# Fused cross-attention kernel on eight cores: first context range loaded ahead of the first pack, with new range order, three-pass projection, norms and gate rows

## The chip, the cores and the metric

The kernel runs on all eight cores of one Trainium2 chip. Each core works on four of the 32 batch rows and no core talks to another. The metric is the device time of the slowest core in microseconds. Smaller is better.

## What is computed

Two layers follow one another. The first attends from x over the context without a mask, gates the result and applies an RMS norm. The second is a layer norm, masked cross-attention with 16 heads, a residual, a second layer norm, and a feed-forward block with a residual.

```python
# layer 0: x (4 x 56 x 256 a core), memory = ctx (4 x 1500 x 128 a core)
memory_proj = einsum('bme,de->bmd', memory, W_mem)
attn = softmax(einsum('bnd,bmd->bnm', x, memory_proj) / sqrt(256))
memory_context = einsum('bnm,bmd->bnd', attn, memory_proj)
gate = sigmoid(concat([x, memory_context]) @ W_gate.T + b_gate)
x = rmsnorm(x + gate * memory_context) * norm_w
# layer 1: 16 heads of 64, media = ctx, masked
q = layernorm(x) @ Wq / 8;  k, v = split(media @ Wkv)
out = softmax(where(mask, q @ k.T, -max)) @ v
x = x + tanh(attn_gate) * (out @ Wo)
x = x + tanh(ff_gate) * (gelu(layernorm2(x) @ W1) @ W2)
```

## The kernel before

**Tiling.** The four batch rows of a core form two halves `h` of two rows each, padded to 64 query rows, so a half fills 128 partitions. Layer 0 goes over the 1500 keys in three ranges `c` of 500. Layer 1 goes over 28 tiles `n`: four batch rows times seven tiles of 128 (head, query) rows. In the usual case the mask leaves only the last 375 keys open to layer 1, and the tiles use those.

**Order of work.** Every engine runs a list of instructions written by hand, in order, and waits on semaphores. Loads are issued by SyncE (`load`) in one queue, in the order written. The names that matter here:

- Loads: `pack1` (x transposed and W_mem, 384 KB), `mrow` (mask rows), `load_ctx(0, c)` (context range c of half 0, 512 KB each), `pack2` (gate weights, 256 KB).
- TensorE start: `queries0` projects x, `turn(c)` transposes context range c into PSUM (`turned`), `gate_weights` multiplies W_mem with the gate weights, `scores0(0, (c,))` makes the scores of a range, `probs0_T` transposes the exponentials of a range, `contexts0(0, c)` multiplies them with the context, then `contexts0_T` and `projections0`.
- VectorE start: `any_attended` and `find_general` read the mask rows and set the flag for the usual or the general path, `turned_in(c)` copies the first batch row's turned range, `maximum0(0, c)` takes a range's row maximum. ScalarE copies the second batch row's turned range and runs `exp0_own(c)`, which needs the maximum.
- Steady loop `fast()`: at step n TensorE makes the scores of tile n+4 (`score_tile`, three passes of split float32r values), transposes tile n+1 (`probs_T`) and, at group ends, multiplies with the values (`attend`). VectorE runs `normalise` (L736), `probs_lo` (L742) and `masked` (L725); ScalarE runs `exp_tile` and `probs_hi`. The rest of layer 0 for half 1 and of layer 1 for half 0 is set into steps of this loop: `rows1(1)` at n = 3, `queries_lo(1, 0)` at n = 8, `attention_out(0, k)` at n = 20 and 22.
- `last_stage()`: what is left of `attention_out`, `values`, `hidden` and `feed_forward_out`.

## Time and profile before

| what | value |
|---|---|
| median of 3 runs | 121.87 us (121.76 to 122.12) |
| the profiled execution | 121.73 us |
| its span on the slowest core (core 7) | 119.9 us |
| spans of the eight cores | 118.2 to 119.9 us |
| TensorE, VectorE, ScalarE, GpSimd busy | 93%, 59%, 51%, 16% of the span |
| DMA moved | 12.03 MB |

The profiled execution takes 1.8 us more than its span, which goes from the first to the last instruction. Engines: PE is TensorE, DVE is VectorE, ACT is ScalarE, POOL is GpSimd, SP is SyncE. Busy times of PE are modelled ends of pipelined matmuls, so a busy PE can still be waiting between two of them.

### The profile page before, as it was taken

The page shows a single profiled execution, that of the slowest core. Times are in us where ns is not written, and L with a number is a line of the kernel's source. Part 1 is how long each engine was busy: PE and PEld are TensorE (multiplying, and loading weights), DVE is VectorE, ACT ScalarE, POOL GpSimd, SP SyncE. Part 2 cuts the span into 40 slices and gives each one's busy share as a digit, 9 for nine tenths or more (in the row PEclk, how much of TensorE's full clock was granted, in tenths as well). Part 3 has the DMA queues.
Part 4 walks back from the last instruction along what each step waited for, and adds up shares of the span by engine and source line. Part 5 has one row for each costly group of instructions (what it writes and reads, how often), then busy time and mean ns, then how long its engine had stood idle before and what let it go on. Part 6 is the DMA issues. An engine that isn't in the chain of part 4 may idle for free.

```text
span 119.9 us, 2322 instructions; the slowest of 8 cores (118.2 to 119.9 us)
## 1 busy us (share of the span) xinstructions
PE 111.6 (93%) x832; PEld 95.7 (80%) x832; DVE 71.0 (59%) x212; ACT 60.9 (51%) x153; POOL 19.6 (16%) x31
## 2 busy tenths in 40 slices
PE   6989799999999999799998999999999999997990
PEld 6854558448997778699988989999998897986980
DVE  0525367458087899987689899957869510033001
ACT  4001785124962956096696877669386521901210
POOL 3000052349970420500000000000002000020000
DMA  3799999999895000000460000000000000001001
GB/s 125 183 282 297 335 299 342 336 246 268 288 307 213 5 0 0 0 5 0 107 243 5 0 0 3 0 5 0 0 0 0 0 5 0 0 0 47 11 8 46
DMA packets 3346, 12.03 MB, mean 100 GB/s; under 512 B 381, under 2 KB 770, under 8 KB 2946
## 3 DMA queue, kind: packets, MB, share of 16 engines
q1 hardware_dynamic: 3320, 11.83, 32.0%
q8 instruction: 8, 0.13, 0.5%
q14 instruction: 8, 0.07, 0.2%
q10 hardware_dynamic: 10, 0.00, 0.0%
HBM read 11.57 MB, written 0.26 MB: 99 GB/s over the span
## 4 chain that ended last, share of the span: by engine, by line
PE 61%; DVE 19%; DMA 6%; issue 6%; ACT 3%; SPq 1%; POOL 1%; DVEq 1%; ACTq 0%; POOLq 0%
PE ps L1104 6%; PE ps L1013 6%; DMA pack<-in_gate_w 6%; PE ps L1112 6%; PE ps L1051 5%; PE ps L1088 4%; PE ps L1040 4%; PE ps L1064 3%; DVE ctxT L725 3%; PE ps L1080 3%; PE ps L1066 3%; PE ps L1065 3%; DVE q_lo L717 3%; PE ps L967 2%; PE ps L1042 2%
## 5 line engine op out<-in xcount | busy, mean ns | idle before, releaser
L452 ACT ACTIVATE ctxT<-ctxT,cmin 128x375 f32<-128x375 f32 x28 | 17.0, 607 | 5.2 <-DVE cmin L725 4.8
L742 DVE TENSOR_TENSOR pT_lo<-ps,pT_hi 125x384 fp32r<-125x384 f32 x28 | 15.5, 552 | 4.8 <-ACT pT_hi L459 4.6
L725 DVE CUSTOM_DVE_ANT_0 ctxT<-ps,mbias 128x375 f32<-128x375 f32 x28 | 15.1, 541 | 2.0 <-PE ps L1042 1.2
L459 ACT ACTIVATE pT_hi<-ps 125x384 fp32r<-125x384 f32 x28 | 13.6, 485 | 3.0 <-PE ps L1051 3.0
L1051 PE MATMUL ps<-ident,ctxT 128*125 128x128 f32 x84 | 13.8, 274 | 0.1
L1051 PEld LDWEIGHTS ps<-ident,ctxT 128*125 128x125 f32 x84 | 12.7, 186 | 0.8 <-DVE ctxT L736 0.7
L736 DVE TENSOR_SCALAR ctxT<-ctxT,rsum 128x375 f32<-128x375 f32 x28 | 12.6, 450 | 1.0
L1040 PE MATMUL ps<-cT_hi,q_hi 128*128 128x376 f32 x28 | 11.5, 412 | 0.8 <-DVE cmin L725 0.7
L1064 PE MATMUL ps<-pT_hi,cn_hi 125*128 125x256 f32 (+1 forms) x36 | 11.8, 328 | 0.0
L1065 PE MATMUL ps<-pT_lo,cn_hi 125*128 125x256 f32 (+1 forms) x36 | 10.8, 300 | 0.0
L1066 PE MATMUL ps<-pT_hi,cn_lo 125*128 125x256 f32 (+1 forms) x36 | 10.8, 300 | 0.0
L322 POOL TENSOR_SCALAR small<-mv 128x1 f32<-128x1 f32 x2 | 0.5, 228 | 55.4 <-DVE mv L690 55.4
L1042 PE MATMUL ps<-cT_hi,q_lo 128*128 128x376 f32 x28 | 9.3, 334 | 0.0
L1041 PE MATMUL ps<-cT_lo,q_hi 128*128 128x376 f32 x28 | 9.3, 333 | 0.0
L464 ACT ACTIVATE oT<-ps 128x256 f32<-128x256 f32 (+1 forms) x12 | 5.0, 419 | 8.3 <-PE ps L1066 8.2
L1104 PE MATMUL ps<-ffT,w_shared 128*128 128x112 f32 x64 | 7.8, 277 | 0.7 <-DVE ffT L705 0.7
L1104 PEld LDWEIGHTS ps<-ffT,w_shared 128*128 128x128 f32 x64 | 7.4, 192 | 1.1 <-issue 0.9
L1013 PE MATMUL ps<-lnT,w_shared 128*128 128x112 f32 x64 | 7.7, 276 | 0.2 <-ACT lnT L427 0.2
L1013 PEld LDWEIGHTS ps<-lnT,w_shared 128*128 128x128 f32 x64 | 7.4, 192 | 0.3 <-issue 0.3
L1088 PE MATMUL ps<-wo,vT 128*128 128x256 f32 x32 | 7.6, 380 | 0.0
L1112 PE MATMUL ps<-ctxT,vT 128*128 128x256 f32 x32 | 7.2, 380 | 0.0
L1064 PEld LDWEIGHTS ps<-pT_hi,cn_hi 125*128 125x128 f32 x36 | 6.8, 188 | 0.3 <-issue 0.2
(121 smaller groups left out, 207.8 us busy)
## 6 DMA issues: line engine op xcount, KB each, us to landing
ctx<-in_ctx SPq DMA_DIRECT2D x6, 512.0 KB, 14.4
ctxT<-in_ctxt SPq DMA_DIRECT2D x3, 500.0 KB, 12.9
w_shared<-in_wq SPq DMA_DIRECT2D x2, 512.0 KB, 15.1
wo<-in_wo SPq DMA_DIRECT2D x1, 1024.0 KB, 21.0
ctxT<-in_w SPq DMA_DIRECT2D x1, 1024.0 KB, 7.3
w_shared<-in_w SPq DMA_DIRECT2D x1, 1024.0 KB, 5.8
wkT<-in_wkt SPq DMA_DIRECT2D x1, 512.0 KB, 16.1
wv<-in_wv SPq DMA_DIRECT2D x1, 512.0 KB, 19.7
```

Source lines behind the costliest of these rows:

```text
L452: nc.scalar.activation(v, v, ACT.Exp, bias=cmin[:, n:n + 1], scale=-1.0, accum_out=sums[:, n:n + 1]).then_inc(a_exp, 1)
L459: nc.scalar.activation(pT_hi[0:KP, u % 2, :, cols], transposed(n), ACT.Copy).then_inc(a_pT, 1)
L725: v.tensor_tensor_reduce(out=sc[:, n % RING, :], in0=ps[:, SB[n % 2], ODD:ODD + CH], in1=mbias[:, b, :], scale=-1.0, scalar=-NEG, op0=ALU. ...
L742: v.tensor_tensor(pT_lo[0:KP, u % 2, :, cols], transposed(n), pT_hi[0:KP, u % 2, :, cols].bitcast(fp32), ALU.subtract).then_inc(v_pT, 1)
L1013: ins = mm(ps[:, QB[h][k], i * T:(i + 1) * T], wq[:, k, t, i * 128:(i + 1) * 128], lnT[:, t, :], start=(t == 0), stop=(t == DT - 1))
L1040: mm(bank, q_hi[:, b, cols], cT_hi[:, b, :], start=True, stop=False)
L1051: ins = tr(ps[0:KP, TBANK + n % TB, t * 128:(t + 1) * 128], sc[:, n % RING, t * KP:(t + 1) * KP], ident[:, :])
L1064: mm(ps[:, OB, 0:w], cn_hi[0:KP, b, t, :], hi, start=(t == 0), stop=False)
L1065: mm(ps[:, OB, 0:w], cn_hi[0:KP, b, t, :], lo, start=False, stop=False)
L1066: ins = mm(ps[:, OB, 0:w], cn_lo[0:KP, b, t, :], hi, start=False, stop=(t == KT - 1))
L1104: ins = mm(ps[:, W1B[h][k], i * T:(i + 1) * T], w1[:, t, f * 128:(f + 1) * 128], ffT[:, t, :], start=(t == 0), stop=(t == DT - 1))
L1112: ins = mm(ps[:, YB[h], 0:D], h1T[:, h, f].rearrange("p j s -> p (j s)"), w2[:, f, :], start=(f == 0), stop=(f == FT - 1))
```

## The change

Five things change together.

1. **Loads.** Context range 0 is loaded first, ahead of `pack1`, and range 1 ahead of `pack2`. TensorE turns range 0 ahead of `queries0`.
2. **Range order.** The start of layer 0 goes range by range: scores of range 1, then turning range 2, then scores of range 2. The turned range 2 has PSUM banks of its own. On VectorE the flag work (`any_attended`, `find_general`) stands behind `q0T` and ahead of the first maximum.
3. **Three passes.** `attention_out` (float32) becomes `attention_out_split`: values and output weights are each split into a float32r high and low part, and three float32r matmuls take the place of one float32 matmul. The splitting is four copies on ScalarE (`out_weights_hi`), four subtractions on GpSimd (`out_weights_lo`) at n = 6, 10, 14 and 16, and four subtractions of values on VectorE (`values_lo`).
4. **Norms.** The sum ahead of each power moves from GpSimd to VectorE, and the layer norm's rows are read tile by tile.
5. **Gate rows.** `gate_rows(1)` moves out of loop step 1 to the start, where fillers stood, and the gate bias becomes two float32r matmuls. `rows1(1)` and `queries1(1, k)` move one loop step back, `queries_lo(1, 0)` stands behind `masked` and in two steps, and the last stage is interleaved more finely.

```diff
-            return ps[:, 3 + j, 0:BANK0]
+            return ps[:, ((3, 4), (3, 4), (5, 6))[c][j], 0:BANK0]
...
+            load_ctx(0, 0)
             load(pack1[:, :], xt_wmem, pack1_in)
             load(mrow[:, :], mask, mrow_in)
-            load_ctx(0, 0)
+            load_ctx(0, 1)
             load(pack2[:, :], gate_w, pack2_in)
-            load_ctx(0, 1)
             load_ctx(0, 2)
...
                 g.tensor_scalar(w, ssq[:, h:h + 1], EPS1 / D, EPS1 * EPS0, ALU.mult, ALU.add).then_inc(p_w, 1)
-                pool.wait_ge(p_w, 4 * h + 1)
-                pool.wait_ge(v_bn, h + 1)
-                g.tensor_tensor(u, w, mv[:, h, 1:2], ALU.add).then_inc(p_w, 1)
-                pool.wait_ge(p_w, 4 * h + 2)
+                g.tensor_scalar(v, ssq[:, h:h + 1], 1.0 / D, EPS0, ALU.mult, ALU.add).then_inc(p_v, 1)
+                pool.wait_ge(v_u, h + 1)
                 g.tensor_tensor(r2, u, neg_half[:, :], ALU.pow).then_inc(p_r2, 1)
-                g.tensor_scalar(v, ssq[:, h:h + 1], 1.0 / D, EPS0, ALU.mult, ALU.add).then_inc(p_w, 2)
-                pool.wait_ge(p_w, 4 * h + 4)
+                pool.wait_ge(p_v, h + 1)
                 g.tensor_tensor(rstd, v, neg_half[:, :], ALU.pow).then_inc(p_rstd, 1)
...
+            def out_weights_lo(k):
+
+                cut = slice(2 * k, 2 * k + 2)
+                pool.wait_ge(a_wo, k + 1)
+                g.tensor_tensor(wo_lo[:, cut, :], wo[:, cut, :], wo_hi[:, cut, :].bitcast(fp32),
+                                ALU.subtract).then_inc(p_wo, 1)
+
...
                 stats(1)
+                pool.wait_ge(pe_c0, 4)
+                g.memset(vT_hi[:, :, :, :, S:SP].bitcast(fp32), 0.0)
+                g.memset(vT_lo[:, :, :, :, S:SP].bitcast(fp32), 0.0).then_inc(p_pad_lo, 1)
+                for k in range(4):
+                    out_weights_lo(k)
+                hidden_pad(0)
...
+            def out_weights_hi(k):
+
+                if k == 0:
+                    act.wait_ge(pe_c0, 4)
+                    act.wait_ge(p_cn, 2)
+                    act.wait_ge(wo_in, 16)
+                nc.scalar.activation(wo_hi[:, 2 * k:2 * k + 2, :], wo[:, 2 * k:2 * k + 2, :], ACT.Copy).then_inc(a_wo, 1)
...
+                    elif n in (6, 10, 14, 16):
+                        out_weights_hi((6, 10, 14, 16).index(n))
                     elif n == 18:
-                        values_in(0, 0)
-                        values_in(0, 1)
+                        values_in(0, 0, True)
...
+            turned_in(0)
+            exp0_own(0)
             act.wait_ge(v_flag, 1)
             act.dma_start(flag_row[0:1, :], flags[:, :]).then_inc(flag_in, 16)
-            turned_in(0)
-            exp0_own(0)
             turned_in(1)
+            turned_in(2)
+            exp0_own(1)
             probs0_in(0, 0)
-            turned_in(2)
-            context_hi(0)
-            exp0_own(1)
             exp0_own(2)
             weights0()
             probs0_in(0, 2)
+            context_hi(0)
...
+                dve.wait_ge(done, h + 1)
+                if layer:
+                    v.tensor_scalar(small[:, h, 5:6], mv[:, k, 1:2], EPS1, None, ALU.add).then_inc(v_u2, 1)
+                else:
+                    dve.wait_ge(p_w, h + 1)
+                    v.tensor_tensor(small[:, h, 1:2], small[:, h, 0:1], mv[:, k, 1:2], ALU.add).then_inc(v_u, 1)
...
+            def values_lo(h, k):
+                cut = slice(4 * k, 4 * k + 4)
+                dve.wait_ge(p_pad_lo, 1)
+                dve.wait_ge(a_v, 2 * h + k + 1)
+                v.tensor_tensor(vT_lo[:, h, cut, :, 0:S],
+                                ps[:, VB[h][k], 0:4 * T].rearrange("p (k j s) -> p k j s", k=4, j=J),
+                                vT_hi[:, h, cut, :, 0:S].bitcast(fp32), ALU.subtract).then_inc(v_v, 1)
...
                         fuse(1)
                     elif n == 3:
                         hat(1)
+                    elif n == 4:
+                        rows_in(1)
                         rms(1)
-                        rows_in(1)
-                    elif n == 8:
-                        queries_lo(1, 0)
                     elif n == 12:
                         queries_lo(1, 1)
+                    elif n == 18:
+                        values_lo(0, 0)
+                    elif n == 19:
+                        values_lo(0, 1)
                     elif n == 23:
                         residual(0)
                     elif n == 24:
@@ -816,6 +875,10 @@
                         rows2_in(0)
                     if n + LEAD < TILES:
                         masked(n + LEAD)
+                    if n in (8, 9):
+                        queries_lo(1, 0, (n - 8,))
+                values_lo(1, 0)
+                values_lo(1, 1)
...
             v.memset(warm[:, :], 1.0).then_inc(v_warm, 1)
-            any_attended()
+            turned_in(0)
             dve.wait_ge(pe_q0, 1)
             v.tensor_scalar(q0T[:, :], ps[:, 6, 0:HALVES * 128], float(D) ** -0.5, None, ALU.mult).then_inc(v_q0, 1)
+            any_attended()
             find_general()
-            turned_in(0)
+            maximum0(0, 0)
+            turned_in(1)
             dve.wait_ge(pe_wz, 1)
             v.tensor_copy(wmz[:, 0, :], ps[:, 5, 0:D]).then_inc(v_wz, 1)
-            maximum0(0, 0)
-            turned_in(1)
+            maximum0(0, 1)
             turned_in(2)
-            maximum0(0, 1)
             maximum0(0, 2)
...
-                    pe.wait_ge(v_cT, c)
-                    pe.wait_ge(a_cTj, c)
+                if c == 1:
+                    pe.wait_ge(v_cT, 1)
+                    pe.wait_ge(a_cTj, 1)
+                elif c == 2:
+                    pe.wait_ge(v_wz, 1)
+                    pe.wait_ge(v_q0, 1)
...
+            def attention_out_split(h, k):
+
+                pe.wait_ge(p_wo, 4)
+                pe.wait_ge(v_v, 2 * h + (2 if h == 0 else k + 1))
+                for j in range(4 * k, 4 * k + 4):
+                    hi, lo = [x[:, h, j].rearrange("p j s -> p (j s)") for x in (vT_hi, vT_lo)]
+                    mm(ps[:, ATTB[h], 0:D], hi, wo_hi[:, j, :], start=(j == 0), stop=False)
+                    mm(ps[:, ATTB[h], 0:D], hi, wo_lo[:, j, :], start=False, stop=False)
+                    ins = mm(ps[:, ATTB[h], 0:D], lo, wo_hi[:, j, :], start=False, stop=(j == HP - 1))
+                if k:
+                    ins.then_inc(pe_att, 1)
...
                     elif n == 1:
-                        gate_rows(1)
-                        contexts0_T(1)
                         projections0(1)
-                    elif n == 3:
+                    elif n == 4:
                         rows1(1)
-                    elif n == 4:
+                    elif n == 5:
                         queries1(1, 0)
-                    elif n == 5:
+                    elif n == 6:
                         queries1(1, 1)
                     elif n == 7:
...
-            def last_stage():
-                attention_out(1, 0)
+            def last_stage(project):
+                hidden(0, 1, (0,))
+                project(1, 0)
                 values(1, 1)
-                hidden(0, 1)
-                attention_out(1, 1)
-                feed_forward_out(0, 0)
-                feed_forward_out(0, 1)
+                hidden(0, 1, (1, 2, 3))
+                project(1, 1)
+                feed_forward_out(0, (0, 1, 2, 3))
+                feed_forward_out(0, (4, 5, 6))
                 rows2(1)
+                feed_forward_out(0, (7,))
                 hidden(1, 0)
                 hidden(1, 1)
-                feed_forward_out(1, 0)
-                feed_forward_out(1, 1)
+                feed_forward_out(1, (0, 1, 2, 3))
+                feed_forward_out(1, (4, 5, 6, 7))
 
             warm_up()
+            turn(0)
+            gate_bias(0)
+            keep_busy(2, 2)
             queries0()
-            gate_bias()
-            keep_busy(2, 2)
-            turn(0)
-            gate_weights()
+            keep_busy(2, 1)
             scores0(0, (0,))
             turn(1)
+            gate_weights()
+            scores0(0, (1,))
+            turn(2)
             probs0_T(0, (0,))
-            turn(2)
-            scores0(0, (1, 2))
+            scores0(0, (2,))
             contexts0(0, 0)
-            probs0_T(0, (1, 2))
+            probs0_T(0, (1,))
+            gate_rows(0, (0,))
+            probs0_T(0, (2,))
             contexts0(0, 1)
             contexts0(0, 2)
-            gate_rows(0, (0,))
+            gate_rows(0, (1,), (0,))
             contexts0_T(0)
-            gate_rows(0, (1,))
+            gate_rows(0, (1,), (1,))
             projections0(0)
```

**TensorE at the start.** Program names: `ident,ctx` is a turn, `pack` 128x256 x2 the queries or the gate weights, `ctxT,q0T` scores, `ident,p` a transpose of exponentials, `ctx,p0T` contexts. Before:

```order
L920 MATMUL ps<-ident,ctx 128x125 x8
L909 MATMUL ps<-pack 128x256 x2
L935 MATMUL ps<-ctxT,q0T 64x500 x2
L920 MATMUL ps<-ident,ctx 128x125 x8
L945 MATMUL ps<-ident,p 125x128 x4
L920 MATMUL ps<-ident,ctx 128x125 x8
L935 MATMUL ps<-ctxT,q0T 64x500 x4
L967 MATMUL ps<-ctx,p0T 64x128 x8
L945 MATMUL ps<-ident,p 125x128 x8
L967 MATMUL ps<-ctx,p0T 64x128 x16
```

With the change, from `queries0` on:

```order
L965 MATMUL ps<-pack 128x256 x2
L960 MATMUL ps<-yd 128x128
L1001 MATMUL ps<-ctxT,q0T 64x500 x2
L986 MATMUL ps<-ident,ctx 128x125 x8
L972 MATMUL ps<-pack 128x256 x2
L1001 MATMUL ps<-ctxT,q0T 64x500 x2
L986 MATMUL ps<-ident,ctx 128x125 x8
L1011 MATMUL ps<-ident,p 125x128 x4
L1001 MATMUL ps<-ctxT,q0T 64x500 x2
L1032 MATMUL ps<-ctx,p0T 64x128 x8
L1011 MATMUL ps<-ident,p 125x128 x4
L1045 MATMUL ps<-pack 128x256
```

Both remaining turns stood ahead of the scores of ranges 1 and 2. Now the scores of range 1 stand ahead of the turn of range 2 and the scores of range 2 behind it, the gate weights come after the turn of range 1, and a gate row (L1045) stands behind the second transpose.

**VectorE at the start.** `any_f` to `flags` is the flag work, `ctxT<-ps` a copy of a turned range, `m<-ps` a maximum. Before:

```order
L598 TENSOR_REDUCE any_f<-mrow 4x4
L844 TENSOR_SCALAR q0T<-ps 128x256
L603 TENSOR_REDUCE any_s<-any_f 4x1
L604 TENSOR_REDUCE any_s<-any_f 4x1
L606 TENSOR_SCALAR any_s<-any_s 4x1
L608 TENSOR_TENSOR flags<-any_s 4x1
L612 COPY ctxT<-ps 128x500
L848 COPY wmz<-ps 128x256
L621 TENSOR_REDUCE m<-ps 128x1
L612 COPY ctxT<-ps 128x500 x2
L621 TENSOR_REDUCE m<-ps 128x1 x2
```

With the change:

```order
L654 COPY ctxT<-ps 128x500
L907 TENSOR_SCALAR q0T<-ps 128x256
L640 TENSOR_REDUCE any_f<-mrow 4x4
L645 TENSOR_REDUCE any_s<-any_f 4x1
L646 TENSOR_REDUCE any_s<-any_f 4x1
L648 TENSOR_SCALAR any_s<-any_s 4x1
L650 TENSOR_TENSOR flags<-any_s 4x1
L663 TENSOR_REDUCE m<-ps 128x1
L654 COPY ctxT<-ps 128x500
L913 COPY wmz<-ps 128x256
L663 TENSOR_REDUCE m<-ps 128x1
L654 COPY ctxT<-ps 128x500
```

The flag work stood ahead of the first copy; now it stands between `q0T` and the first maximum, and a copy and a maximum take turns.

**TensorE in the last stage.** `halves_w,vT_hi` are passes of the split projection, `oT,wv` values, `ffT,w_shared` hidden. Before:

```order
L1088 MATMUL ps<-wo,vT 128x256 x4
L1080 MATMUL ps<-oT,wv 64x112 x8
L1104 MATMUL ps<-ffT,w_shared 128x112 x8
L1088 MATMUL ps<-wo,vT 128x256 x4
L1112 MATMUL ps<-ctxT,vT 128x256 x8
L1000 MATMUL ps<-ident,ya 128x128 x2
L1104 MATMUL ps<-ffT,w_shared 128x112 x16
L1112 MATMUL ps<-ctxT,vT 128x256 x8
```

With the change, two hidden matmuls stand first, then twelve passes of which the last three open this piece:

```order
L1158 MATMUL ps<-halves_w,vT_hi 128x256
L1159 MATMUL ps<-halves_w,vT_hi 128x256
L1160 MATMUL ps<-halves_w 128x256
L1148 MATMUL ps<-oT,wv 64x112 x8
L1185 MATMUL ps<-ffT,w_shared 128x112 x6
L1158 MATMUL ps<-halves_w,vT_hi 128x256
```

Eight of one kind became twelve of a shorter kind for the two projections, and the hidden block of half 0 is cut in two around the values.

## Rows read from the trace of the kernel before

**Rows 1.** Three stretches: length, busy of PE, PEld, DVE, ACT, POOL, then PEclk, DMA, GB/s.

```profile
1.00:36.00 35.00, 33.15 (x239) 24.58 (x240) 17.46 (x44) 15.59 (x35) 13.84 (x16) 1.00 0.93 284
36.00:99.00 63.00, 60.94 (x481) 55.95 (x480) 50.55 (x162) 40.57 (x111) 4.59 (x8) 1.00 0.09 28
99.00:117.00 18.00, 17.29 (x116) 15.19 (x114) 2.29 (x6) 4.72 (x8) 0.78 (x2) 1.00 0.04 11
```

**Rows 2.** Chain that ended last: start us, us, engine and line.

```profile
2.01 7.30 DMA pack<-in_gate_w
9.36 1.13 PE ps L909 x4
10.49 1.01 PE ps L935 x4
11.52 0.69 DVE m L621
12.24 0.78 ACT p L392 x2
...
18.80 1.97 PE ps L967 x32
```

**Rows 3.** Timeline of the first 15 us: start us, us, engine, line.

```profile
3.59 1.70 DVE L598 TENSOR_REDUCE any_f<-mrow 4x4 f32<-4x1500 uint8 x1 [2.59 <-DMA mrow<-in_mask]
...
4.62 1.74 PE L902 MATMUL ps<-pack 128*128 128x256 f32 x4
...
6.40 0.42 DVE L844 TENSOR_SCALAR q0T<-ps 128x256 f32<-128x256 f32 x1 [1.11 <-PE ps L902]
...
7.14 0.15 DVE L608 TENSOR_TENSOR flags<-any_s 4x1 int32<-4x1 f32 x1
...
11.41 1.07 PE L920 MATMUL ps<-ident,ctx 125*128 125x125 f32 x8
...
12.52 0.68 DVE L612 COPY ctxT<-ps 128x500 f32<-128x500 f32 x1 [0.31 <-PE ps L920]
...
12.91 0.58 ACT L387 ACTIVATE ctxT<-ps 128x500 f32<-128x500 f32 x1
...
13.86 0.60 ACT L412 ACTIVATE p0T<-ps 125x512 f32<-125x512 f32 x1 [0.38 <-PE ps L945]
```

**Rows 4.** Instructions on tile ctx up to 40 us.

```profile
L239 SPq DMA_DIRECT2D ctx<-in_ctx x6: 350/540/2480, 1.6 to 12.3; - x6
...
DMA to landing us min/median/max: 6.4/14.4/20.8
```

**Rows 5.** The first 6 us, columns as in Rows 1.

```profile
0.00:6.00 6.00, 4.95 (x20) 4.59 (x20) 1.87 (x2) 1.49 (x2) 1.11 (x9) 1.00 0.58 154
```

**Rows 6.** Timeline from 40 to 80 us.

```profile
40.66 1.94 POOL L301 TENSOR_TENSOR cn_lo<-ctx,cn_hi 125x768 fp32r<-125x768 f32 x1 [5.26 <-ACT cn_hi L383]
...
41.46 1.34 DVE L736 TENSOR_SCALAR ctxT<-ctxT,rsum 128x375 f32<-128x375 f32 x1
...
50.42 0.44 PE L1000 MATMUL ps<-ident,ya 128*128 128x128 f32 x2 [0.78 <-DVE ya L695]
...
63.42 0.41 PE L1040 MATMUL ps<-cT_hi,q_hi 128*128 128x376 f32 x1 [0.50 <-DVE cmin L725]
...
79.56 0.56 DVE L742 TENSOR_TENSOR pT_lo<-ps,pT_hi 125x384 fp32r<-125x384 f32 x1 [0.90 <-ACT pT_hi L459]
```

**Rows 7.** Line L736: ns min/median/max.

```profile
L736 DVE TENSOR_SCALAR ctxT<-ctxT,rsum x28: 414/417/1343, 39.5 to 92.8; 128x375 f32<-128x375 f32 x28
```

**Rows 8.** Chain that ended last, from 98 us.

```profile
98.57 0.12 PE ps L1065
...
99.17 1.73 PE ps L1088 x8
...
105.53 3.47 PE ps L1112 x16
...
109.91 3.80 PE ps L1104 x32
```

164 lines of the change are left out of this document (96 added, 68 removed).

## The prediction, made before the changed kernel was run

> **What bounds the kernel now.** I read the three stretches first, then the chain of work that ended last, then the timeline where an engine waits, and last the landings.
>
> The table of stretches [rows 1] shows three parts. Up to 36 us the loads run at 284 GB/s, VectorE and ScalarE are about half busy, and a long chain of dependent steps sets the pace. From 36 to 99 us TensorE is busy for 60.9 and VectorE for 50.6 of 63 us. From 99 us on TensorE works almost alone. The chain at the start [rows 2] goes from the landing of the gate weights (2.01 + 7.30 = 9.3 us) over `gate_weights` to the scores of range 0 at 10.5 us, then maximum, exponential, transposes, and ends with the context products of ranges 1 and 2 at 18.80 + 1.97 = 20.8 us. Behind that point half 0 goes through gate, norm and queries with no slack, so what the start loses is passed on to the end. All terms below are on the clock of core 7, the slowest, and count against the profiled execution of 121.73 us; the median of the three runs is 0.14 us above it.
>
> **The start: range order and the early range.** `pack1` is now second in the queue. It lands where range 0 did, since the bytes up to and with it are the same 896 KB: issued at 1.6 us, 6.4 us to landing, so at 8.0 us [rows 4]. Range 0, alone in front, is landed, turned and copied by then. Step by step:
>
> - `queries0` costs 1.13 us, as four instructions of the same form did at 9.4 us [rows 2], then `q0T` 0.42 [rows 3]; with handoffs of 0.05 to 0.15 us the scores of range 0 run from 9.7 to 10.7 us. That is 0.8 us ahead of before, where they started at 10.5.
> - VectorE now does the flag work here: 1.70 us for `any_f` and four small operations as long as the last, 0.15 [rows 3], so it is busy until 11.9 us. It had been done while VectorE waited. The first maximum thus runs to 12.6 us, 0.4 us later than before, and the lead is gone.
> - ScalarE's exponential takes 0.78 [rows 2], its copy of range 1 takes 0.58 [rows 3]: done at 14.0 us. TensorE has by then done the turn of range 1 (1.07 [rows 3]) and the gate weights (1.13) and waits from 13.0 us.
> - Scores of range 1: 14.15 to 15.15. Turn of range 2: to 16.2. The copies (0.68 on VectorE [rows 3]) to 16.9. Scores of range 2: 16.95 to 17.95.
> - ScalarE: its copy to 16.8, the exponential of range 1 to 17.55, the copy of range 0's transposed exponentials (0.60 [rows 3]) to 18.15. TensorE then runs without a gap: contexts of range 0 (half of 1.97 [rows 2]) to 19.2, a transpose (four instructions, half a turn and its handoff, 0.65) to 19.85, the gate row (half of 1.13) to 20.4, a transpose to 21.05, contexts of ranges 1 and 2 (1.97) to 23.0 us.
>
> So the point that was reached at 20.8 us is reached at 23.0: +2.2 us. The old order overlapped the turn and the copies of range 2 with the exponential of range 0; the new one puts them in series. Norm sums and per-tile reads remove a handoff or two between GpSimd and VectorE; I take 0.1 us from bounds of 0 and 0.3 (two small operations of 0.15 [rows 3]). The loads behind have room: they only shift relative to a later consumer. Gate rows and the split bias stand where fillers stood and cost nothing while TensorE waits there; if that cover were gone they would cost two thirds of 1.13 us. At the loop's start: +2.1 us.
>
> **The loop.** The split projection replaces 8 instructions that take 1.73 us by 12 at 0.12 us each, which is the pace of three-pass matmuls with 256 columns, so 1.44 [rows 8]. Two of four projections lie here, 0.58 us, where VectorE waited (0.90 at 79.6 us [rows 6]) and TensorE is the bound: -0.6, and the two added `values_lo` fit into that wait. `queries_lo` behind `masked` removes a stall in which TensorE waited 0.50 for `cmin` [rows 6]: -0.4. `rows1(1)` one step later lets TensorE work through its wait of 0.78 at 50.4 us [rows 6], but it waits there for VectorE, and VectorE's row of work stays as long, so I take -0.1 of it. For the same reason the gate rows and bias taken out of step 1 bring nothing.
>
> The new cost is on GpSimd. `cn_lo` (L301) took 1.94 us for 768 columns; the four `out_weights_lo` have 512, so 1.3 each. While L301 ran, one `normalise` (L736) took 1.34 us in place of 0.42, and it ended 0.2 us after L301 did [rows 6, 7]. Four new subtractions may each do this: at least 0, at most 4 x 0.92 = 3.7 us of VectorE time. An average hit is half of that, and half of it falls into VectorE's waits: +0.9. ScalarE's four copies of about 0.6 lie in its idle time (40.6 busy of 63 [rows 1]). Together the loop gives -0.2.
>
> On this pair of engines, SBUF — State Buffer in the Trainium skill (section "Who interferes with whom") says that a VectorE operation in a two-port mode and a GpSimd operation exclude each other for the whole instruction. By that rule, the trace agrees: 0.92 us of extra time in one L736, and a release at the end of L301. Taken at its strictest it would put the full 3.7 us on the path and the time at 125.2.
>
> **The last stage.** Two split projections give -0.6. From the end of the second projection at 105.5 us, TensorE needs 3.47 for the feed-forward of half 0 and starts `hidden(1, 0)` only at 109.9 [rows 8], 4.4 later. Now the transposes of `rows2(1)` stand ahead of the last feed-forward block, which covers the copies behind them, and the VectorE copies come ahead of `results(0)`: 3.47 + 0.3 for the transposes and a wait, so -0.6. The subtraction of values on VectorE is covered by the hidden block that is cut in two around the values. Together -1.2 us.
>
> **Sum.** 121.73 + 2.1 - 0.2 - 1.2 = 122.4 us.
>
> **The rivals.**
>
> 1. *`pack1` lands early and the change is faster.* In the first 6 us 154 x 6 = 924 KB moved [rows 5], more than the 896 KB up to and with `pack1`; if the queue were served strictly in order it would land at 6.0 us. The row of range 0 (8.0 for the same bytes) speaks against it. At 6.0 the scores of range 0 start 2 us sooner, but range 1 still has to land, with 1.4 MB ahead and at this rate not before 9 us; this leaves about 1.6 of it: 120.8. It decides the sign where `pack1` lands before 7.5 us.
> 2. *TensorE is the bound of the early loop after all.* Then the gate rows (two matmuls, 1.13 [rows 2]) and half as much for the bias come off: 122.4 - 1.7 = 120.7 in full, 121.5 at half. Its busy share speaks for it, its wait of 0.78 us for VectorE [rows 6] against.
> 3. *The lock of GpSimd and VectorE hits the path.* If all four subtractions cost 0.92 on it, 122.4 + 2.8 = 125.2; two of them, 123.3. VectorE's small margin (50.6 of 63) speaks for it, the waits at 79.6 against.
> 4. *TensorE starts slowly.* The four instructions of `queries0` took 1.74 us at 4.6 us, and 1.13 in the same form at 9.4 [rows 2, 3]. With a gap between the warm-up and the turn it may stay at the slower pace through `queries0` and the first scores: +0.6 and up to +1.0: 123.5.
>
> **The numbers.** A difference of 0.3% (0.37 us) is about what a measurement of this kernel can tell from none. The sum as worked out has 0.45, with its own range of 121.9 to 123.0; rival 1 and a full rival 2 have 0.17, a half rival 2 has 0.13, rival 3 has 0.15, rival 4 has 0.10. Of the first, a third falls within 0.3% of before. This gives faster 0.26, same 0.22, slower 0.52. The range from 120.9 to 123.8 leaves out the strictest ends of rivals 1 to 3.
>
> **What would show it.** The scores of range 0 at 9.7 us and the flag work between `q0T` and the first maximum; TensorE waiting near 13 to 14 us; the last context product of half 0 ending near 23.0 instead of 20.8; 12 projection passes in 1.44; `hidden(1, 0)` within 3.8 us of the last projection; L736 above 1 us beside each `wo_lo`. The prediction is wrong if that product ends before 21.5 us, or if the loop from its first score tile to its last `attend` shortens or grows by more than 1 us.

## The result and the profile after

The changed kernel took 126.51 us (median of 7 runs), the kernel before 122.12 us (median of the same number of runs): a ratio of 1.037, with a 95% interval from 1.033 to 1.040. The forecast was 122.4 us with a range up to 123.8, so the loss of 4.4 us is some six times the 0.7 that was foreseen, and outside the range. Comparisons leave out runs in which cores of one die ran at a lower clock throughout, which happened now and then with several of the kernels, the one before among them.

The slowest core is now core 1. First its three stretches, with the columns of [rows 1], and then short ones around two places that matter below.

```profile
1.00:36.00 35.00, 31.77 (x205) 22.91 (x207) 15.05 (x39) 13.32 (x32) 11.68 (x15) 0.90 0.90 271
36.00:99.00 63.00, 58.67 (x468) 54.42 (x464) 52.61 (x167) 42.81 (x116) 12.49 (x15) 0.97 0.10 35
99.00:117.00 18.00, 17.88 (x150) 16.20 (x149) 5.89 (x14) 6.07 (x12) 0.76 (x2) 1.00 0.03 10
```

```profile
6.00:8.00 2.00, 1.20 (x9) 1.06 (x10) 0.12 (x1) 0.12 (x1) 0.00 (x0) 0.96 1.00 269
8.00:10.00 2.00, 2.00 (x8) 1.69 (x9) 0.56 (x1) 0.47 (x1) 0.00 (x0) 0.50 0.93 312
12.00:14.00 2.00, 2.00 (x5) 0.43 (x6) 1.90 (x6) 0.00 (x0) 0.00 (x0) 0.50 0.99 322
14.00:16.00 2.00, 2.00 (x12) 1.68 (x11) 1.32 (x3) 1.31 (x3) 0.00 (x0) 0.83 0.98 310
...
66.00:68.00 2.00, 0.00 (x0) 0.00 (x0) 1.96 (x7) 2.00 (x7) 0.42 (x1) 1.00 0.00 0
68.00:70.00 2.00, 1.98 (x11) 1.98 (x12) 1.97 (x6) 0.16 (x2) 0.86 (x1) 0.82 0.00 0
70.00:72.00 2.00, 2.00 (x8) 2.00 (x7) 0.49 (x2) 0.13 (x1) 0.00 (x0) 0.50 0.03 8
```

The granted clock (third column from the right) is at 0.50, that is 1.2 of 2.4 GHz, from 8 to 14 us and again around 71 us. The profile before shows 1.00 throughout. On this core both falls come behind a stretch in which TensorE did nothing. The next rows are the timeline of core 1 around the first: TensorE waits 2.39 us for range 0, then turns range 0 at full pace and works at half pace behind it. L960 are fillers, products whose result is not used.

```profile
1.06 3.35 PE L955 MATMUL ps<-yd 128*128 128x128 f32 x14 [1.06 <-DVE yd L904]
6.80 1.04 PE L986 MATMUL ps<-ident,ctx 125*128 125x125 f32 x8 [2.39 <-DMA ctx<-in_ctx]
...
8.46 1.22 PE L960 MATMUL ps<-yd 128*128 128x128 f32 x4
9.47 1.91 PE L965 MATMUL ps<-pack 128*128 128x256 f32 x4
...
11.90 1.94 PE L1001 MATMUL ps<-ctxT,q0T 128*64 128x500 f32 x4
```

`queries0` (L965) takes 1.91 us and the scores of range 0 (L1001) 1.94, where [rows 2] had 1.01. On core 7 range 0 landed at once, TensorE idled 0.60 us, and the same steps are fast and early:

```profile
5.02 1.04 PE L986 MATMUL ps<-ident,ctx 125*128 125x125 f32 x8 [0.60 <-DMA ctx<-in_ctx]
...
6.97 1.03 PE L965 MATMUL ps<-pack 128*128 128x256 f32 x4
7.83 0.38 PE L960 MATMUL ps<-yd 128*128 128x128 f32 x2
8.52 1.06 PE L1001 MATMUL ps<-ctxT,q0T 128*64 128x500 f32 x4 [0.30 <-DVE q0T L907]
```

VectorE of core 1 next: the flag work (L640 to L650) stands between `q0T` and the first maximum (L663), as the prediction had it.

```profile
11.42 0.42 DVE L907 TENSOR_SCALAR q0T<-ps 128x256 f32<-128x256 f32 x1 [2.86 <-PE ps L965]
11.76 1.69 DVE L640 TENSOR_REDUCE any_f<-mrow 4x4 f32<-4x1500 uint8 x1
...
13.90 0.15 DVE L650 TENSOR_TENSOR flags<-any_s 4x1 int32<-4x1 f32 x1
13.98 0.66 DVE L663 TENSOR_REDUCE m<-ps 128x1 f32<-128x500 f32 x1
```

The last context product of half 0 ends at 24.6 us on this core (the chain, answering to the last row of [rows 2]):

```profile
22.67 1.92 PE ps L1032 x32
```

The second idle stretch is in the middle of the loop. `queries_lo(1, 0)` makes the low part of half 1's first queries, in two blocks, and the semaphore `v_q` counts such blocks. L1108 is the first product of a score tile; the one at 68.02 is tile 14, the first of half 1, which waits for `v_q` >= 6. The VectorE rows show both blocks of `queries_lo(1, 0)` (L765), each behind a `masked` (L773).

```profile
64.82 0.42 PE L1108 MATMUL ps<-cT_hi,q_hi 128*128 128x376 f32 x1
...
68.02 0.44 PE L1108 MATMUL ps<-cT_hi,q_hi 128*128 128x376 f32 x1 [2.11 <-DVE q_lo L765]
```

```profile
65.36 0.62 DVE L765 TENSOR_TENSOR q_lo<-ps,q_hi 128x448 fp32r<-128x448 f32 x1
...
66.88 0.54 DVE L773 CUSTOM_DVE_ANT_0 ctxT<-ps,mbias 128x375 f32<-128x375 f32 x1
...
67.34 0.62 DVE L765 TENSOR_TENSOR q_lo<-ps,q_hi 128x448 fp32r<-128x448 f32 x1
```

The `normalise` line, answering to [rows 7], and the last stage, answering to [rows 8]:

```profile
L784 DVE TENSOR_SCALAR ctxT<-ctxT,rsum x28: 415/417/1356, 42.6 to 98.8; 128x375 f32<-128x375 f32 x28
```

```profile
105.26 0.36 PE L1158 MATMUL ps<-halves_w,vT_hi 128*128 128x256 f32 x1
...
106.85 0.99 PE L1148 MATMUL ps<-oT,wv 128*64 128x112 f32 x16
...
110.80 3.18 PE L1194 MATMUL ps<-ctxT,vT 128*128 128x256 f32 x14
...
114.67 3.79 PE L1185 MATMUL ps<-ffT,w_shared 128*128 128x112 f32 x32
```

**The distances between fixed points.** In the timelines of all eight cores I read the start or end of eight instructions of TensorE. In these two kernels six of the seven distances between them are the same on all cores to 0.04 us (the one exception is core 3 before, with 10.55 us to the last context product), so a single profile tells a difference of 0.1 us there. In us; where cores differ, lowest and highest:

```
                        before       after        after - before, slowest cores
first scores0 starts    8.8 - 10.4   8.5 - 12.1   +1.5
to last ctx product     10.35        12.67        +2.3
to score tile 0         14.57        14.37        -0.2
tile 0 to 13            26.5         25.9         -0.6
tile 13 to 14           1.59         3.20         +1.6
tile 14 to 20           11.6         11.5 - 12.8  +1.2
to last attend          24.2         24.2          0.0
to TensorE's end        18.0         16.9         -1.1
```

The last column is core 1 after against core 7 before; its sum is +4.7 us, and the two profiled executions differ by 126.51 - 121.73 = 4.8.

### The profile page after: what moved, and what is told of

Same layout as the page of the kernel before. It is cut to its first block, busy times and chain, and to the rows that moved or that the text cites. A ratio compares the mean times of both kernels' runs of the same rounds, so it can differ in the third digit from the quotient of the medians.

```text
span 124.6 us, 2375 instructions; the slowest of 8 cores (120.1 to 124.6 us)
## 1 busy us (share of the span) xinstructions
PE 113.3 (91%) x842; PEld 97.7 (78%) x842; DVE 74.2 (60%) x220; ACT 63.0 (51%) x159; POOL 25.3 (20%) x36
## 4 chain that ended last, share of the span: by engine, by line
PE 76%; DVE 13%; DMA 5%; issue 3%; ACT 1%; DVEq 0%; ACTq 0%
PE ps L1185 6%; PE ps L1081 6%; PE ps L1194 6%; PE ps L1001 5%; PE ps L1119 5%; DMA ctx<-in_ctx 5%; PE ps L1032 5%; PE ps L1108 5%; PE ps L1132 4%; PE ps L1134 3%; PE ps L1094 3%; PE ps L1133 3%; PE ps L1110 3%; PE ps L1109 3%; PE ps L1148 3%
## 5 line engine op out<-in xcount | busy, mean ns | idle before, releaser
L773 DVE CUSTOM_DVE_ANT_0 ctxT<-ps,mbias 128x375 f32<-128x375 f32 x28 | 15.1, 541 | 2.4 <-PE ps L1110 1.9
L784 DVE TENSOR_SCALAR ctxT<-ctxT,rsum 128x375 f32<-128x375 f32 x28 | 13.2, 472 | 1.0
L1108 PE MATMUL ps<-cT_hi,q_hi 128*128 128x376 f32 x28 | 11.2, 401 | 2.2 <-DVE q_lo L765 2.1
L1134 PE MATMUL ps<-pT_hi,cn_lo 125*128 125x256 f32 (+1 forms) x36 | 11.4, 316 | 0.0
L359 POOL TENSOR_TENSOR halves_w<-wo,halves_w 128x512 fp32r<-128x512 f32 x4 | 5.1, 1282 | 24.1 <-ACT halves_w L506 24.1
L1108 PEld LDWEIGHTS ps<-cT_hi,q_hi 128*128 128x128 f32 x28 | 5.4, 194 | 3.7 <-DVE q_lo L765 2.3
L306 POOL TENSOR_TENSOR cT_lo<-ctxT,cT_hi 128x752 fp32r<-128x752 f32 x2 | 3.6, 1783 | 20.1 <-ACT cT_hi L404 20.0
```

The source lines that it names most:

```text
L773: v.tensor_tensor_reduce(out=sc[:, n % RING, :], in0=ps[:, SB[n % 2], ODD:ODD + CH], in1=mbias[:, b, :], scale=-1.0, scalar=-NEG, op0=ALU. ...
L1108: mm(bank, q_hi[:, b, cols], cT_hi[:, b, :], start=True, stop=False)
L1134: ins = mm(ps[:, OB, 0:w], cn_lo[0:KP, b, t, :], hi, start=False, stop=(t == KT - 1))
```

## The experiments

All kernels below are the changed one with the edit shown, unless another start is named. They ran on four chips, with the kernel before beside them. In 21 of its 44 runs there it took 121.4 to 122.5 us, with a mean clock of at least 0.997 on every core. In 22 it took 123.0 to 125.4, and in each of these one to three cores had a mean clock of 0.972 to 0.986 (in the profiles here, one stretch of half clock makes 0.986). One run took 124.4 without such a core. So stretches of half clock are not new with the change. Where they lay in those runs no profile shows.

**1. The blocks of `queries_lo(1, 0)` together.**

```
+                    elif n == 8:
+                        queries_lo(1, 0)
...
-                    if n in (8, 9):
-                        queries_lo(1, 0, (n - 8,))
```

> The changed kernel with one thing undone: VectorE computes both blocks of queries_lo(1, 0) at n = 8, ahead of that step's masked, as the kernel before does; the second block no longer stands in step 9. Theory A: TensorE's idle 2.11 us ahead of score tile 14 (the first of half 1, which waits for v_q >= 6) comes from that second block alone, and the fall of the granted clock to 0.50 for 3.4 us right behind it, seen on three cores, comes from the idle. Then tile 14 starts within 0.3 us of its turn, no half clock is seen at 69 to 73 us on any core, and the kernel takes 126.5 - 2.1 - 1.3 = 123.1 us (122.8 to 124.5). Rival B: the idle stands for VectorE and GpSimd holding each other up (the out projection's low parts), and the block would be as late anywhere: then less than 0.7 us is gained, 125.8 to 126.5 us.

It took 123.65 us (median of 10), 2.9 less than the changed kernel and still 1.4% more than the one before. Tile 13 to 14 is 1.59 us again on every core, tile 14 to 20 is 11.6 on every core, and no core has a half clock there. Theory A holds.

**2. The same split alone, in the kernel before.**

> The kernel before with one part of the change alone: the two blocks of queries_lo(1, 0) behind masked at n = 8 and n = 9 instead of together ahead of masked at n = 8. Theory A: the wait of tile 14 for v_q >= 6 is there in this kernel too: tile 13 to tile 14 takes 3.2 us instead of 1.59, the granted clock falls to 0.50 behind it on some cores, 1.3 us more where it does: 123.3 to 125.0 us against 121.7 to 122.1. Rival B: the stall needs the other parts (three passes on GpSimd and VectorE, later queries1): then within 0.5 us of the kernel before.

124.78 us (median of 4), ratio 1.021 (1.014 to 1.027). TensorE of core 5 shows the same wait, and the clock falls behind it:

```profile
65.03 0.44 PE L1040 MATMUL ps<-cT_hi,q_hi 128*128 128x376 f32 x1 [2.11 <-DVE q_lo L717]
```

```profile
66.00:68.00 2.00, 2.00 (x8) 2.00 (x8) 1.01 (x4) 0.00 (x0) 0.00 (x0) 0.50 0.04 8
```

So this one small edit, alone, makes the kernel 2.1% slower. It needs none of the other parts.

**3. 16 warming products, and then also 9 in the loop's wait.** `WARM` is the number of products on constant data that TensorE makes while it waits for the first load.

```
-    WARM = 7
+    WARM = 16
```

```
+                if n == QT * J:
+                    pe.wait_ge(v_s, n - 1)
+                    for _ in range(9):
+                        mm(ps[:, SB[n % 2], 0:128], warm[:, :], warm[:, :], start=True, stop=True)
                 pe.wait_ge(v_q, 4 * h + (2 if k < 3 else 4))
```

> The changed kernel with 16 warming products ahead of the first turn instead of 7, so that TensorE's idle of 2.39 us ahead of turn(0) (4.4 to 6.8 us) is mostly filled. Theory A: the idle lets the granted clock fall to 0.50 (7.9 to 14.7 us on the slowest core), and queries0 (1.91 us instead of 1.13) and scores0 (1.94 instead of 1.01) are at that clock. Then queries0 takes 1.1 to 1.2 us, scores0 of range 0 starts about 1 us earlier and the whole start gains 1.5 to 2.0 us: 124.5 to 125.2 us. Rival B: the slow pace comes from loads that still arrive beside it, or from the start of the chip; then queries0 stays at 1.7 us or more and the time within 0.3 us of 126.5.

> The run with 16 warming products, with one thing added: TensorE makes 9 warming products into score tile 14's own bank while it waits for the second block of queries_lo(1, 0), about 1.9 us of the 2.1 us idle. The tile is not earlier, since it waits for the same block. Theory A: the fall of the granted clock to 0.50 behind this place (six of eight cores and more in the timed runs of the run with 16 products) comes from the idle; filled, no core shows it, every core's mean clock is 0.997 or more, and the slowest cores come down by the 1.3 us that the half clock costs: 124.0 to 124.5 us instead of 125.55. The wait for the block itself, 1.6 us from tile 13 to tile 14 beyond the usual 1.59, stays. Rival B: the clock falls for another reason (the total of work so far, the other cores); then the mean clocks stay at 0.986 and the time at 125.3 to 125.7 us.

With 16 products: 125.55 us (125.39 to 125.67). `queries0` takes 1.03 us on every core and the first scores start between 9.5 and 10.9 us instead of 8.5 and 12.1: the slow cores gain 1.2 us, the fast ones lose 1. The slow pace is gone, as in theory A; its gain of 1.5 to 2.0 was too high, since the products themselves hold back a core whose load is early. That the wait alone brings the slow pace is not shown, as the added products both fill it and lengthen the work ahead of it (the last section has a core that is slow behind almost no wait). With the wait in the loop filled as well: 124.12 us (124.02 to 124.28), and no clock under 0.997 on any core of any run. Tile 13 to 14 stays at 3.2 us. The two microseconds behind the wait, on core 0 of the first kernel, with a granted clock of 0.50:

```profile
66.00:68.00 2.00, 2.00 (x8) 2.00 (x9) 1.97 (x6) 0.00 (x0) 0.65 (x1) 0.50 0.00 0
```

And the wait with the fill (L1105), on core 1 of the second kernel, with the stretch behind it at 1.00:

```profile
64.14 2.17 PE L1105 MATMUL ps<-yd 128*128 128x128 f32 x18
66.41 0.44 PE L1112 MATMUL ps<-cT_hi,q_hi 128*128 128x376 f32 x1
```

```profile
66.00:68.00 2.00, 1.90 (x13) 1.71 (x13) 1.96 (x5) 0.56 (x2) 1.24 (x1) 1.00 0.00 0
```

The stall is thus two costs: 1.6 us of waiting, and 1.3 to 1.6 us of half clock behind it, on the cores where it comes.

**4. The start taken apart.** The first kernel undoes the early range alone (the edit below, with 8 warming products and with the flag work of VectorE and ScalarE back ahead of range 0's copies), the second the whole start.

```
-            load_ctx(0, 0)
             load(pack1[:, :], xt_wmem, pack1_in)
             load(mrow[:, :], mask, mrow_in)
+            load_ctx(0, 0)
             load_ctx(0, 1)
...
             warm_up()
-            turn(0)
+            queries0()
             gate_bias(0)
             keep_busy(2, 2)
-            queries0()
-            keep_busy(2, 1)
+            turn(0)
             scores0(0, (0,))
```

> The changed kernel with the early context range alone undone: pack1 and the mask row are loaded ahead of range 0, TensorE makes queries0 first (8 warming products), then turns range 0; the search for masked rows and its DMA issue stand ahead of range 0's copies, as before. The new order of the ranges, of the gate weights (behind turn(1)), three passes, norms and gate rows stay. Theory A: the early range costs what the anchors show, scores0(0, 0) 1.5 us later on cores that idle, and the new order of the ranges costs the rest of 12.67 against 10.35 us from there to the last context product. Then scores0 of range 0 starts at 8.5 to 10.5 us at the full clock and the time is 1.5 to 2.5 us under the changed kernel: 124.0 to 125.0 us. Rival B: nearly all of the start's loss comes with the early range, the flag work on the path included: then 122.5 to 123.5 us. Rival C: the early range is worth nothing either way: 126.2 to 126.8 us.

> The changed kernel with the whole order of the start as in the kernel before (loads, TensorE, VectorE, ScalarE, the banks of the turned ranges), up to the last context product of half 0; three passes, norms, gate rows and the last stage stay as changed. Theory A: the start alone costs 3.8 us (last context product at 24.6 against 20.8 us on like cores), and nothing behind it depends on it: 122.5 to 123.2 us, within 0.5% of the kernel before, with the stall of 2.1 us ahead of score tile 14 still there. Rival B: some of the loss is given back in the loop because TensorE then waits for other things there (the GpSimd chain of the norms, the context loads of half 1): 123.5 to 125 us.

To the last context product: 11.58 us with the early range undone, 10.35 with the old start, 12.67 in the changed kernel; first scores at 8.8 to 10.0 and 9.2 to 11.0 us. So the early range, with the place that it gives the flag work, costs 1.1 us in this distance, and the order of the ranges 1.2. The rest of the 3.8 us lies ahead of it, in the range's late landing and the slow pace behind that. Behind this point nothing differs, theory A of the second. The times, 124.88 us (median of 11) and 124.60 (median of 6), do not fall by as much. In both the stall of the loop is still there, and the half clock behind it hits other cores in each run: in the profile of the second, six of eight. For the second that is 1.4 us above the range that I expected, and in that of rival B, though no distance behind the start changed as rival B had it.

**5. The flag work moved.**

```
-            any_attended()
-            find_general()
             maximum0(0, 0)
             turned_in(1)
...
+            any_attended()
             maximum0(0, 1)
+            find_general()
```

> The changed kernel with only the search for masked rows moved: the first reduction behind the copy of the gate weights, the small ones behind maximum0(0, 1), ScalarE's DMA issue behind exp0_own(1). Theory A: the 2.3 us that VectorE spends on it between q0T and the first maximum delays that maximum by 1.0 us, and everything up to the last context product hangs on it; from scores0(0, 0) to the last context product 11.6 us instead of 12.67 on every core, nothing else moves. Rival B: the second range's scores wait for its load or for ScalarE anyway; then still 12.5 us or more.

ScalarE's part of the flag work moves too, behind its second exponential. The first maximum comes 1.0 us sooner, but the distance is 12.10 us on the four fastest cores, not 11.6 (the single run took 125.28 us): half of the gain is lost again, because the small flag operations now hold up the copy of range 2, whose turn ended at 13.7 us (core 4):

```profile
13.98 0.13 DVE L645 TENSOR_REDUCE any_s<-any_f 4x1 f32<-4x3 f32 x1
...
14.46 0.66 DVE L654 COPY ctxT<-ps 128x500 f32<-128x500 f32 x1
```

**6. What the order of the ranges costs.** Two kernels that start as the first of experiment 4: one puts the gate weights back ahead of the first scores, the other moves `turn(2)` as well (TensorE's part of its edit against that start is shown; on VectorE the copy of range 2 moves ahead of the second maximum). The second kernel also has the blocks of `queries_lo(1, 0)` together and five fillers ahead of `turn(0)`.

```
             turn(0)
+            gate_weights()
             scores0(0, (0,))
             turn(1)
-            gate_weights()
-            scores0(0, (1,))
             turn(2)
+            scores0(0, (1,))
```

> The run with the pack first and the new order of the ranges, with the gate weights' product put back where the kernel before has it, ahead of scores0(0, (0,)) instead of behind turn(1); their pack is loaded ahead of range 1 again. Theory A: of the 1.23 us by which the new order is longer than the old from scores0(0, 0) to the last context product, 1.03 us are the four products of the gate weights, which stood in the wait for range 0's copies and now stand on the path between turn(1) and the second range's scores: 10.5 to 10.7 us instead of 11.58 on every core. Rival B: the interval is set by ScalarE (exponentials and copies of the ranges in turn): 11.3 us or more.

> The run with the pack first and the gate weights ahead of scores0(0, (0,)) showed that the gate weights' place was not the cost of the new range order. In its trace turn(2) stands behind scores0(0, (1,)), which waits 1.14 us for ScalarE's copy of range 1 (queued behind the exponential of range 0). Here turn(2) stands ahead of those scores, right behind turn(1), which its own banks (5 and 6) allow; VectorE's copy of range 2 stands ahead of maximum0(0, 1). Blocks of queries_lo(1, 0) together, 5 warming products ahead of turn(0). Theory A: turn(2) fills the wait, ScalarE copies range 2 right behind range 1, the last scores end 5.3 us behind the first instead of 7.1 (old order: 6.1); from scores0(0, 0) to the last context product 9.5 to 9.8 us instead of 11.58 and, in the old order, 10.35. With scores0(0, 0) at 9.9 to 10.8 us the time is 119.4 to 120.0 us. Rival B: ScalarE is the bound of this stretch and the exponential of range 1 comes later by the copy put ahead of it; 10.5 us or more, 120.3 us or more.

The gate weights' place changed nothing: 11.58 us again, and theory A fell. Its single run took 126.31 us, with three cores at a half clock, one of them at the start as well. Where the gate weights stood TensorE now waits, for ScalarE's copy of range 1 (core 2):

```profile
12.77 1.06 PE L1001 MATMUL ps<-ctxT,q0T 128*64 128x500 f32 x4 [1.14 <-ACT ctxT L413]
13.76 1.07 PE L986 MATMUL ps<-ident,ctx 125*128 125x125 f32 x8
```

`turn(2)` (13.76) stands behind those scores. Moved ahead of them it fills the wait, and the distance falls to 10.82 us; I expected 9.5 to 9.8. The scores end 1.3 us sooner, but the context product then waits for ScalarE's copy of the exponentials, which stands behind the exponential of range 1 (core 4):

```profile
15.90 1.09 PE L1032 MATMUL ps<-ctx,p0T 125*64 125x128 f32 x16 [0.44 <-ACT p0T L438]
```

120.85 us (median of 10), ratio 0.992 (0.989 to 0.995). So of 1.23 us the place of `turn(2)`, with its copy, explains 0.76; the rest is about as long as this wait for ScalarE, and no run takes that wait away. The gate row that now stands between two transposes is not it: from the start of these transposes to the context products of range 1 it is 1.50 us with the row (core 4) and 1.46 in the old order without it.

**7. Does the early range pay once its costs are gone?**

> The changed kernel with the early range and the new order of the ranges kept and the three costs seen so far taken away: 13 warming products instead of 7, the search for masked rows and its DMA issue behind the first maximum and the copies of range 1 (instead of ahead of the first maximum), and the blocks of queries_lo(1, 0) together. Theory A: from scores0(0, 0) to the last context product 11.6 us instead of 12.67, no half clock at the start or at 66 to 70 us, scores0(0, 0) between 9.3 and 11 us; TensorE ends at 115.5 to 117.1 us: 120.3 to 121.7 us, so even with its costs taken off the early range is no faster than the old start with the same mending (119.9). Rival B: the early range pays once the costs are gone: under 119.9 us.

> The same order of the ranges with the early range kept: range 0 is loaded first and turned ahead of queries0, 13 warming products, the gate weights between queries0 and scores0(0, (0,)), their pack loaded ahead of the mask row; turn(2) right behind turn(1); the search for masked rows moved out of the way, into VectorE's waits behind the contexts and behind fuse(0) (0.4 us of its 1.7 us stick out); blocks of queries_lo(1, 0) together. Theory A: freed of its other costs the early range is worth nothing, since queries0 now needs the later of two loads: scores0(0, 0) at 9.5 to 11 us, no earlier than with the pack first; 9.6 us to the last context product, 119.6 to 120.6 us, within 0.3 us of the run beside it or above. Rival B: range 0's copies done ahead of queries0 bring scores0(0, 0) to 8.5 to 9.5 us, and the time to 118.5 to 119.3 us.

The first took 121.52 us (121.48 to 121.52), with 12.10 us in the distance where I expected 11.6, for the reason found in experiment 5. The second took 120.60 us (120.51 to 121.01), first scores at 9.5 to 10.4 us and 10.82 us to the last context product on most cores; the run beside it, with the pack first, 120.85, first scores at 9.6 to 10.8. The difference of 0.25 us is at the edge of what can be told. The early range is worth about that at most, and it needs the longer warming.

**8. The old start with the blocks together, and what the three passes are worth.** `keep_busy(2, n)` makes n fillers. The first kernel has both edits undone; the second has also the fp32 projections of the kernel before; the third differs from the first in where the blocks stand at n = 8; the fourth fills the wait ahead of `turn(0)` (`keep_busy(2, 7)` for `keep_busy(2, 2)`).

> The changed kernel with both undone that the first experiments pointed to: the start in the order of the kernel before, and the two blocks of queries_lo(1, 0) together at n = 8. Three passes, norms, gate rows and the shorter last stage stay. Theory A: the parts add up. From scores0(0, 0) to the last context product 10.35 us (as in the run with the old start), from there to the end of TensorE's work 94.6 us (as in the run with the blocks together, core 0: 21.06 to 115.62), so 104.9 us against 106.75 in the kernel before; no half clock at 66 to 70 us. That is 1.8 us less than before: 119.9 us (119.5 to 120.8), ratio 0.985. Rival B: something else of the changed parts gives the gain back (GpSimd's low parts against VectorE, other cores starting later): 121.0 to 122.0 us.

> As the run beside it (old start, blocks of queries_lo together), and the out projection as in the kernel before: fp32 products of vT and wo, no high and low parts of wo and vT on ScalarE, GpSimd and VectorE. Norms, gate rows and last stage stay. Theory A: the three passes are worth about what the prediction said (0.6 us in the loop, and part of the 1.1 us behind the last attend), less the contention of the 1.28 us subtractions on GpSimd, some tenths: the time is 0.8 to 1.5 us longer than the run beside it. Rival B: contention eats the gain, the two are within 0.3 us. Rival C: most of the gain of the last stage is the products' order (hidden(0, 1) first, feed-forward products split), not the passes: 0.3 to 0.7 us longer.

> The run with the old start and both blocks of queries_lo(1, 0) at n = 8, but behind that step's masked instead of ahead of it. The prediction counted this place as a gain of 0.4 us. Theory A: masked(12) comes 0.9 us earlier, but the blocks are 0.4 us later for tile 14, which then waits: from tile 9 to tile 14 between 12.0 us (as in the run beside it, 10.45 and 1.58) and 12.5 us, no gain. Rival B, as predicted: 11.6 us.

> The run with the old start and the blocks of queries_lo together, with 7 warming products instead of 2 between gate_bias(0) and turn(0), where TensorE waits for range 0. In that run one core idled 2.01 us there, its clock fell to 0.50, and it began scores0(0, 0) at 13.0 us against 8.9 to 10.5 us on the others. Theory A: the fill holds the clock, no core begins scores0(0, 0) behind 11 us, and every undisturbed run takes 119.6 to 120.2 us, under both kernels. Rival B: cores whose range 0 lands early are held up by the five products (1.1 us at full clock), and as the slowest core sets the time nothing is won: 120.3 to 121 us.

The first: in two of its four runs no core's record shows a half clock, and these took 119.71 and 120.04 us; the other two took 121.26 and 122.35. From the first scores to TensorE's end it needs 104.9 us, before 106.75: the gains add up as in theory A, in the runs without a half clock. In its profiled run (122.35 us) core 6 lost 2.5 us at the start, in the same way as the changed kernel:

```profile
9.50 1.86 PE L983 MATMUL ps<-ident,ctx 125*128 125x125 f32 x8 [2.01 <-DMA ctx<-in_ctx]
11.16 1.92 PE L972 MATMUL ps<-pack 128*128 128x256 f32 x4
```

With fp32 projections: 120.29 to 120.48 us in three such runs of five; the others took 122.03 and 122.32. The last stage is 17.33 us instead of 16.87, and tile 20 to the last `attend` 24.28 instead of 24.21. So the three passes bring 0.46 us at the end and 0.07 in the loop, and the copies and subtractions for them cost nothing on the path. The rest of the gain of the last stage, 18.0 - 17.33 = 0.67 us, comes with the new order of its products or with the norms' reads, which changed with it. In the kernel before TensorE waited there for VectorE, and with either projection in the new order it does not:

```profile
109.91 3.80 PE L1104 MATMUL ps<-ffT,w_shared 128*128 128x112 f32 x32 [0.71 <-DVE ffT L705]
```

With the blocks behind `masked` at n = 8, tile 13 to 14 takes 1.74 us instead of 1.59, tile 14 to 20 takes 11.7 instead of 11.6: a loss of 0.3 us where the prediction had a gain of 0.4. The single run took 122.76 us; two of its cores had a half clock, one of them began its first scores at 12.4 us.

With the wait ahead of `turn(0)` filled: 120.41 us (120.25 to 120.73), no half clock on record in any run, first scores at 9.9 to 10.8 us. Ratio 0.989 (0.982 to 0.995). The fill makes the time steady, as in theory A, and costs some 0.5 us against the best runs without it, so that the time falls in the range of rival B. This version beats both kernels: by 1.7 us the kernel before on the same chip (122.08), by some 6 us the changed one.

## Why the prediction was wrong, step by step

*The first scores at 9.7 us.* Wrong on both sides. Where TensorE's idle was short they started at 8.5 us: `queries0` began at 6.97 us on core 7 with no wait, so `pack1` had landed by then and not at 8.0, as rival 1 had it; it landed at 5.7 to 7.8 us on the eight cores. Where range 0 came late they started at up to 12.1 us, at half pace. The kernel ends with its slowest core, so the second set the time. The prediction took the row of the landings for one number; the landing of range 0 alone differs by over 2 us between cores (TensorE's wait for it is 0.16 to 2.39 us). It also put at nothing what stands between the turn and `queries0`, as a cover of TensorE's wait. On core 1 there was nothing to cover: `pack1` had landed at 7.8 us, and the gate bias and the fillers held `queries0` back until 9.47. That is 1.5 of the 2.2 us by which the scores were late there; most of the rest is `queries0` itself, with 1.91 in place of 1.13.

*TensorE starts slowly* was rival 4, with 0.6 to 1.0 us and a chance of 0.10. It happened on six of eight cores, and cost more: from the start of `turn(0)` to the first scores core 7 takes 3.5 us (5.02 to 8.52), core 1 takes 5.1 (6.80 to 11.90) and core 2 takes 6.0. This chance was the first large error: [rows 2, 3] had the slow 1.74 beside the fast 1.13. The slow pace was there before the change on five of eight cores, where `queries0` took 1.4 to 2.1 us. It was over there before the turn of range 0, which took 1.02 to 1.05 us on every core; the change puts that turn, the fillers and the first scores into it.

*From the first scores on.* The chain was worked out as 23.0 - 9.7 = 13.3 us and took 12.67: the steps and their order were as foretold (flag work ahead of the maximum, the wait for ScalarE's copy, `turn(2)` in series). On core 1 the last context product ended at 24.6 us, 1.6 later than forecast, all of it from the late and slow beginning. Of the 2.3 us lost in this distance, the flag work's place is up to 1.1 and the order of the ranges 1.2 (experiments 4 to 6).

*The blocks of `queries_lo`, -0.4.* This is the step that failed outright, by +1.6 us of waiting and, on the slowest cores, +1.3 of half clock behind it: 2.9 of the 4.4 us. The prediction saw a `masked` that would come sooner and took TensorE's wait of 0.50 us at 63.42 [rows 6] as saved. That wait is the one ahead of tile 14, and it became 2.11. It did not ask who waits for the second block: `score_tile(14)` for `v_q` >= 6, in order behind tile 13, with all of TensorE's later work queued behind it. The block had left step 8 and stood a whole step of VectorE (65.36 to 67.34 us, five operations and a second `masked`) later.

*`rows1` later and gate rows out of the loop, -0.1 and 0.* Tile 0 to 13 is 0.6 us shorter, in the changed kernel and in each run built on it, and the way from the last context product to tile 0 is 0.2 us shorter. That is a third of rival 2, and fits TensorE as the bound of the early loop in part; which of the moved products brings it was not tried.

*GpSimd against VectorE, +0.9.* It cost 0.0 on the path. With the low parts gone (experiment 8), tile 14 to 20 is the same and tile 20 to `attend` 0.07 us longer. The `normalise` of 1.36 us is there without them too, beside `cn_lo`. Of the four subtractions only the second held up a `normalise`, by 0.6 us on each of the eight cores of the changed kernel and on none once the blocks were together (experiment 1). On core 1:

```profile
67.58 1.28 POOL L359 TENSOR_TENSOR halves_w<-wo,halves_w 128x512 fp32r<-128x512 f32 x1 [8.07 <-ACT halves_w L506]
```

```profile
68.07 1.00 DVE L784 TENSOR_SCALAR ctxT<-ctxT,rsum 128x375 f32<-128x375 f32 x1
```

This one ends 0.2 us behind L359, as the one of [rows 6] did behind L301, but 1.00 - 0.42 = 0.6 us once, off the path, is not 0.9 on it. Rival 3 is excluded.

*The split projections, -0.6 in the loop and -0.6 at the end.* -0.07 and -0.46. A projection takes 1.59 us from its first product to the next instruction (105.26 to 106.85) where 1.44 was worked out, and 1.82 in fp32 measured the same way; and in the loop the time that TensorE gains is not on the path, as it waits elsewhere there.

*The last stage, -1.2.* -1.1: right in size, but as 0.46 from the passes and 0.67 from the order or the norms' reads. From the end of the last projection (110.8 us) to `hidden(1, 0)` (114.67) it takes 3.9 us, against 3.8 foretold and 4.4 before.

*Sum.* +2.1 became +3.6 (1.5 + 2.3 - 0.2), -0.2 became +2.2, -1.2 became -1.1: 121.7 + 4.7 = 126.4, and 126.5 without the rounding.

## What to carry to other kernels

Before an instruction is moved one step later, look up every wait on its semaphore and ask which of the waiting ones stands in an in-order queue with work behind it: a block of 0.6 us, moved by one loop step, cost 2.9 us here. Warm TensorE until its first load has landed on the late cores too, at the price of what it holds back on the early ones (1.0 us in experiment 3); and judge a load by its latest core, since with eight cores the mean does not count. Where stages hang on each other by fixed distances, measure these in one profile: they told 0.1 us apart while the times of whole runs scattered by 1 us and more.
